# Half of the heads get q scaled on GpSimd, their maximum subtracted on TensorE and one exponential; the lists of pieces are rearranged

## The chip, the cores and the metric

One Trainium2 chip, a program on 8 of its cores. The metric is the device time of the slowest core in microseconds (us). Each core works on its own 640 tokens of a batch; nothing is exchanged between cores.

## The reference

A causal single-head attention with a LayerNorm comes first (4 x 1024 tokens, 128 wide). Then six layers follow, of which each does, with 16 heads of 64 and a local window of 32:

```python
t = shift_tokens(x); q, k, v = split(t @ Wqkv)            # per head
q, k = l2norm(q) * qs, l2norm(k) * ksc                    # then rotary tables with scales
sim  = einsum(q, [k of the window before, k of this one]) * 8   # masked to 32 back
x    = softmax(sim) @ v @ Wo + x
xn   = LayerNorm(shift_tokens(x)) * g + bln
x    = (a * gelu(gate)) @ W2 + b2 + x                     # a, gate = split(xn @ W1 + b1)
```

and a last residual with LayerNorm ends it.

## The kernel before

Each core holds 640 tokens as 5 tiles of 128; 6 layers make 30 tiles. The feed-forward part of a layer runs over three chunks, of 256, 256 and 128 tokens (A, B, C below). Every engine has one list of pieces, written out by hand at the end of its block; a loop over steps emits the list once for each step, and a piece is given its tile or chunk by the number subtracted (`at_tile(s - 34, values, 0)`). Only differences of these numbers within one list matter: they say how many tiles a piece runs ahead of another. Between engines there are only semaphores. So an instruction that waits holds up all that stands behind it in its engine's list.

For a tile T the pieces are, in the order of the data: `fetch` (ScalarE rounds x to xs_hi, VectorE makes xs_lo), `project_k`, `project_q`, `values` (TensorE), `square_k`, `square_q` (ScalarE), `rotate_*`, `sum_*`, `floor_*` (VectorE), `norm_k`, `norm_q` (GpSimd, the power -0.5 of the 16 sums of squares), `add_k`, `add_q` (GpSimd, the two halves of the rotation), `scale_k` (VectorE, k times its norm), `turn_k`, `turn_q` (TensorE transposes) and `copy_k`, `copy_q` (ScalarE). q stays unscaled: its norm `rn` goes in as the scale of the exponential. `scores` (L647) writes heads 0 to 7 into PSUM bank 4 and heads 8 to 15 into bank 5; `top` (L1088) takes the maximum per head, `bias` (L1094) makes minus maximum times norm, and `exps` (L887) runs eight exponentials of 128x64 for each half, one per head, since scale and bias are per head and row. Then `turn_p`, `copy_p`, `weigh` (L664, into banks 4 and 5 again), `share` (L1118, divides by the sums of `total` and `inverse`), `turn_o`, `copy_o`, `outputs`, `add_x`.

As `weigh` and `scores` use the same banks, scores of tile k wait for share of tile k-1, and weigh of tile k for the exponentials of tile k. The transposes and `values` take banks 6 and 7 in turn, each waiting for the copy out of the bank. Chunk pieces stand between: `shift`, `mean`, `centre`, `squares` (GpSimd), `variance`, `add_eps`, `deviation` (GpSimd), `diagonal`, `spread`, `normed`, `gain` (ScalarE), `low_part` (VectorE), `up`, `gates` (ScalarE, Gelu), `hidden`, `down`, `add_y`. Gelu and Exp use different tables of ScalarE, so each chunk brings two table loads. The weights of the next layer are rounded on ScalarE (`round_weights`) and their rest made on GpSimd (`split_weights`), one piece each for K, Q, W1 and V per layer.

TensorE's list before, with k the tile of `values`:

```python
values(k,0) down(k) values(k,1) mean(k+1) turn_q(k,0) project_k(k+1) variance(k+1) turn_p(k-1)
project_q(k+1,0) turn_k(k,0) spread(k+1) turn_k(k,1) project_q(k+1,1) weigh(k-1) turn_q(k,1)
up(k+1,0) up(k+1,1) scores(k,0) turn_o(k-1) scores(k,1) up(k+1,2) outputs(k-1)
```

Of the kernel before, what the change touches and what calls it, by code (L numbers as in the profile page):

```python
# [24 lines left out]
P = 128  # L25
# [31 lines left out]
def build(nc, t):  # L57
    ctx = ExitStack()
    with ctx:
# [55 lines left out]
        mx = sb("mx", [P, 2, HEADS])  # L115
        nb = sb("nb", [P, 2, HEADS])
# [78 lines left out]
        STEPS = range(-3, ALL + 86)  # L195
# [182 lines left out]
        with nc.Block() as block:  # L378
# [50 lines left out]
            def _(pool):  # L429
# [74 lines left out]
                for s in STEPS:  # L504
                    at_chunk(s - 54, squares)
                    at_chunk(s - 54, deviation)
                    at_tile(s - 55, norm_q)
                    at_weights(s - 54, split_weights, V_PIECE)
                    at_weights(s - 55, split_weights, K_PIECE)
                    at_chunk(s - 58, last_deviation)  # L510
                    at_tile(s - 54, add_k)
                    at_weights(s - 55, split_weights, Q_PIECE)
                    if s == -3:
                        rest_of_first()
                    at_tile(s - 54, add_q)
                    at_weights(s - 55, split_weights, W1_PIECE)
                    at_tile(s - 54, norm_k)

            @block.tensor
            def _(pe):  # L520
# [80 lines left out]
                def turn_q(T, j):  # L601
                    pe.wait_ge(q_added, T + 1)
# [44 lines left out]
                def scores(T, j):  # L647
# [14 lines left out]
                    mm.then_inc(s_done, 1)  # L662

# [76 lines left out]
                for s in STEPS:  # L740
                    at_tile(s - 34, values, 0)
                    at_chunk(s - 34, down)
                    at_tile(s - 34, values, 1)
                    at_chunk(s - 33, mean)
                    at_tile(s - 34, turn_q, 0)
                    at_tile(s - 33, project_k)
                    at_chunk(s - 33, variance)
                    at_tile(s - 35, turn_p, 0)
                    at_tile(s - 35, turn_p, 1)
                    at_tile(s - 33, project_q, 0)  # L750
                    at_chunk(s - 37, last_turn)
                    at_tile(s - 34, turn_k, 0)
                    at_chunk(s - 33, spread)
                    at_tile(s - 34, turn_k, 1)
                    at_tile(s - 33, project_q, 1)
                    at_tile(s - 35, weigh)
                    at_tile(s - 34, turn_q, 1)
                    at_chunk(s - 33, up, 0)
                    at_chunk(s - 33, up, 1)
                    at_tile(s - 34, scores, 0)  # L760
                    at_tile(s - 35, turn_o, 0)
                    at_tile(s - 35, turn_o, 1)
                    at_tile(s - 34, scores, 1)
                    at_chunk(s - 33, up, 2)
                    at_tile(s - 35, outputs)
                    if s == -3:
                        rest_of_first()

            @block.scalar
            def _(act):  # L770
# [21 lines left out]
                nc.scalar.copy(vnat[:, :, :].rearrange("p k c -> p (k c)"), banks(6, 2)).then_inc(s1_v, 1)  # L792
# [544 lines left out]
```

## Time and profile before

| | us |
|---|---|
| median of 3 runs (650.15 to 650.62) | 650.47 |
| the profiled execution | 648.95 |
| its span, slowest core (the cores lie at 643.1 to 647.1) | 647.1 |
| TensorE busy | 571.1 (88%) |
| VectorE busy | 513.5 (79%) |
| ScalarE busy | 521.0 (81%) |
| GpSimd busy | 410.2 (63%) |

Busy time counts instructions that work on data, not waits and not the issuing of DMAs. PE is TensorE's matmuls, PEld its weight loads beside them, DVE VectorE, ACT ScalarE, POOL GpSimd. Line numbers are those of the kernel before. The granted clock (PEclk) is a share of 2.4 GHz.

### The profile page before, as it was taken

How to read it: one execution, taken by the hardware profiler on the slowest of the kernel's cores; microseconds unless marked ns; L12 is line 12 of the kernel's file. 1: busy time of each engine (PE TensorE's matmuls, PEld its weight loads, DVE VectorE, ACT ScalarE, POOL GpSimd, SP SyncE). 2: the span in 40 equal slices, each digit the busy share in tenths (PEclk: the TensorE clock that was granted, in tenths of full speed). 3: DMA queues.
4: the chain of work that ended last, by engine and by line, in shares of the span. 5: the costliest groups of instructions: out<-in, count | busy, mean ns of one | idle time of the engine just before them, and what ended most of it. 6: DMA issues, size and time to landing. Idle time of an engine off the chain costs nothing.

```text
span 647.1 us, 18098 instructions; the slowest of 8 cores (643.1 to 647.1 us)
## 1 busy us (share of the span) xinstructions
PE 571.1 (88%) x6615; PEld 457.9 (71%) x6615; DVE 513.5 (79%) x932; ACT 521.0 (81%) x1115; POOL 410.2 (63%) x204
## 2 busy tenths in 40 slices
PE   5966799999998999999899999899999998998774
PEld 2644578778787777787687778687777786876663
DVE  0758988888897788988888988798988897988333
ACT  3614888989898989898989898999889888989621
POOL 7537777675785675875865876776776665755101
PEclk9978899999999999999999999999999999999985
DMA  8321434343433242433342432443332223221200
GB/s 224 90 83 42 103 84 104 78 104 88 120 96 81 75 108 68 123 96 78 88 110 71 124 82 72 110 102 101 96 90 47 66 67 92 67 68 36 49 1 21
DMA packets 34593, 55.11 MB, mean 85 GB/s; under 512 B 9806, under 2 KB 14156, under 8 KB 34508
## 3 DMA queue, kind: packets, MB, share of 16 engines
q1 hardware_dynamic: 31258, 50.45, 31.0%
q10 hardware_dynamic: 3250, 3.52, 2.1%
q8 instruction: 55, 0.90, 0.6%
q14 instruction: 30, 0.25, 0.1%
HBM read 22.14 MB, written 0.33 MB: 35 GB/s over the span
## 4 chain that ended last, share of the span: by engine, by line
PE 55%; ACT 18%; issue 11%; DVE 8%; POOL 6%; ACTq 1%; DMA 1%; SPq 0%; DVEq 0%; POOLq 0%
PE ps L598 14%; ACT prob L894 10%; PE ps L659 8%; PE ps L671 6%; PE ps L680 6%; POOL rn L472 4%; PE ps L619 3%; PE ps L620 3%; PE ps L621 3%; DVE on L1122 2%; PE ps L655 2%; PE ps L714 2%; ACT L894 2%; DVE t L1040 2%; PE ps L716 2%
## 5 line engine op out<-in xcount | busy, mean ns | idle before, releaser
L894 ACT ACTIVATE prob<-ps,nb,rn 128x64 f32<-128x64 f32 x480 | 148.9, 418 | 6.7 <-DVE nb L1100 6.0
L477 POOL TENSOR_TENSOR rn<-ss,half 128x16 f32<-128x16 f32 x30 | 87.2, 2906 | 35.1 <-DVE ss L1081 35.1
L485 POOL TENSOR_TENSOR t<-t 128x1024 f32<-128x1024 f32 x30 | 71.0, 2367 | 53.2 <-DVE t L1040 53.1
L472 POOL TENSOR_TENSOR rn<-ss,half 128x16 f32<-128x16 f32 x30 | 87.6, 2920 | 22.3 <-DVE ss L1077 21.3
L481 POOL TENSOR_TENSOR t<-t 128x1024 f32<-128x1024 f32 x30 | 72.7, 2422 | 38.3 <-DVE t L1040 38.3
L1036 DVE TENSOR_TENSOR t<-ps,rot 128x1024 f32<-128x1024 f32 x60 | 73.2, 1220 | 20.8 <-ACT sq L845 19.4
L598 PE MATMUL ps<-ident,t 128*128 128x128 f32 x480 | 72.8, 279 | 17.1 <-ACT vsb L874 9.3
L598 PEld LDWEIGHTS ps<-ident,t 128*128 128x128 f32 x480 | 54.0, 141 | 37.4 <-issue 24.4
L1040 DVE TENSOR_TENSOR t<-ps,rot 128x512 f32<-128x512 f32 x120 | 76.7, 681 | 0.0
L868 ACT COPY kpad<-ps 64x512 f32<-64x512 f32 x120 | 69.3, 577 | 2.5 <-PE ps L598 1.0
L659 PE MATMUL ps<-kpad,qT 128*32 128x128 f32 x1920 | 64.9, 276 | 0.0
L680 PE MATMUL ps<-oT,wo 128*128 128x128 f32 x480 | 60.5, 279 | 1.5 <-ACT oT L828 1.0
L619 PE MATMUL ps<-wqk_lo,xs_hi 128*128 128x512 f32 x120 | 57.0, 475 | 4.6 <-DVE xs_lo L1017 4.5
L671 PE MATMUL ps<-vbd,pT 128*32 128x128 f32 x1920 | 60.3, 279 | 0.7 <-DVE ysh L1159 0.7
L659 PEld LDWEIGHTS ps<-kpad,qT 128*32 128x32 f32 x1920 | 48.7, 109 | 16.3 <-issue 16.3
L671 PEld LDWEIGHTS ps<-vbd,pT 128*32 128x32 f32 x1920 | 52.1, 112 | 11.3 <-issue 10.3
L680 PEld LDWEIGHTS ps<-oT,wo 128*128 128x128 f32 x480 | 55.9, 192 | 5.3 <-issue 4.8
L1092 DVE TENSOR_REDUCE mx<-ps 128x8 f32<-128x512 f32 x60 | 41.3, 689 | 18.5 <-PE ps L659 18.5
L828 ACT COPY pT<-ps 128x512 f32<-128x512 f32 x60 | 33.5, 588 | 21.7 <-PE ps L598 15.6
L621 PE MATMUL ps<-wqk_hi,xs_hi 128*128 128x512 f32 x120 | 49.2, 410 | 0.0
L620 PE MATMUL ps<-wqk_hi,xs_lo 128*128 128x512 f32 x120 | 49.2, 410 | 0.0
L828 ACT COPY oT<-ps 128x512 f32<-128x512 f32 x60 | 32.7, 593 | 17.5 <-PE ps L598 17.5
(130 smaller groups left out, 1358.0 us busy)
## 6 DMA issues: line engine op xcount, KB each, us to landing
vbd<-vsb SPq DMA_DIRECT2D x480, 64.0 KB, 2.0
raw<-in_wqkv SPq DMA_DIRECT2D x18, 512.0 KB, 3.7
rot<-in_rot SPq DMA_DIRECT2D x6, 640.0 KB, 4.5
wo<-in_wo ACTq DMA_DIRECT2D x5, 512.0 KB, 4.2
raw<-in_w SPq DMA_DIRECT2D x6, 341.0 KB, 3.2
qk_sc<-in_qk_sc SPq DMA_DIRECT2D x6, 128.0 KB, 5.9
w<-in_w ACTq DMA_DIRECT2D x5, 128.0 KB
t<-in_xT SPq DMA_DIRECT2D x1, 512.0 KB, 4.1
```

What stands on the lines that cost most here:

```text
L472: nc.gpsimd.tensor_tensor(rn[:, T % 2, 1, :], ss[:, T % 2, 1, :], half[:, :], ALU.pow).then_inc(k_norm, 1)
L477: nc.gpsimd.tensor_tensor(rn[:, T % 2, 0, :], ss[:, T % 2, 0, :], half[:, :], ALU.pow).then_inc(q_norm, 1)
L481: nc.gpsimd.tensor_tensor(t1[:, 1, :], t1[:, 1, :], t2[:, 1, :], ALU.add).then_inc(k_added, 1)
L485: nc.gpsimd.tensor_tensor(t1[:, 0, :], t1[:, 0, :], t2[:, 0, :], ALU.add).then_inc(q_added, 1)
L598: mm = nc.tensor.transpose(ps[:, bank, m * P:(m + 1) * P], src[:, o:o + P], ident[:, :])
L619: nc.tensor.matmul(ps[:, bank, :], xs_hi[:, T % 2, :], lo, start=True, stop=False)
L659: mm = nc.tensor.matmul(ps[w * WIN:(w + 1) * WIN, 4 + j, (m % 4) * P:(m % 4 + 1) * P], qT[:, T % 2, m, w * WIN:(w + 1) * WIN], kpad[:, m, ...
L671: mm = nc.tensor.matmul(ps[w * WIN:(w + 1) * WIN, 4 + m // 4, (m % 4) * P:(m % 4 + 1) * P], pT[:, m, w * WIN:(w + 1) * WIN], vbd[:, T % 2, ...
L680: mm = nc.tensor.matmul(ps[:, 1, 0:P], wo[:, m, :], oT[:, m, :], start=(m == 0), stop=(m == PAIRS - 1))
L894: e = nc.scalar.activation(prob[:, n * DH:(n + 1) * DH], banks(4, 2)[:, n * DH:(n + 1) * DH], ACT.Exp, bias=nb[:, T % 2, n:n + 1], scale=r ...
L1036: nc.vector.tensor_tensor(by_head(t1[:, g, :]), src, cos, ALU.mult).then_inc(done, 1)
L1040: nc.vector.tensor_tensor(by_head(t2[:, g, :])[:, :, e:e + DH // 2], src[:, :, DH // 2 - e:DH - e], sin, ALU.mult).then_inc(done, 1)
```

## The change

Heads 8 to 15: `scale_q` multiplies their half of the added q by the norm on GpSimd, and `turn_q(T, 1)` waits for it (`q_ready`). `top(T, 1)` takes the negated maximum, rounded to fp32r, and a new TensorE piece `lower` adds it to bank 5 by a product with the identity. `exps(T, 1)` is then a single exponential of 128x512 without scale and bias. `bias` is left for heads 0 to 7 alone. An fp32r copy of the identity is made once. All lists are rearranged (weight pieces too).

```diff
+                def scale_q(T):
+                    pool.wait_ge(q_added, T + 1)
+                    pool.wait_ge(q_norm, T + 1)
+                    q = by_head(t1[:, 0, HALF * DH:])
+                    nc.gpsimd.tensor_tensor(q, q, per_head(rn[:, T % 2, 0, HALF:], HALF), ALU.mult).then_inc(q_ready, 1)
...
                 def turn_q(T, j):
-                    pe.wait_ge(q_added, T + 1)
+                    pe.wait_ge(q_ready if j else q_added, T + 1)
...
+                def lower(T):
+                    pe.wait_ge(top_ready, T + 1)
+                    nc.tensor.matmul(ps[:, 5, :], identr[:, :], per_head(nmax[:, T % 2, :], HALF), start=False, stop=True,
+                                     skip_group_check=True).then_inc(lowered, 1)
...
+                    if j:
+                        act.wait_ge(lowered, T + 1)
+                        nc.scalar.activation(prob[:, 512:1024], ps[:, 5, :], ACT.Exp).then_inc(exp_done, 1)
+                        return
...
+                    if h:
+                        nc.vector.tensor_reduce(nmax[:, T % 2, :], by_head(ps[:, 5, :]), AX.X, ALU.max, negate=True).then_inc(top_ready, 1)
```

The lists after, by the same reading (k is shifted so that one window of the prediction reads straight down):

```python
# TensorE
down(k) values(k,0) lower(k-1) values(k,1) mean(k+1) project_k(k+1) variance(k+1) turn_p(k-1)
project_q(k+1,0) turn_k(k,0) spread(k+1) turn_k(k,1) project_q(k+1,1) weigh(k-1) turn_q(k)
up(k+1,0) up(k+1,1) turn_o(k-1,0) scores(k,0) turn_o(k-1,1) up(k+1,2) scores(k,1) outputs(k-1)
# ScalarE
gates(k,0) copy_o(k-2) round K gates(k,1) gates(k,2) exps(k-1,0) fetch(k+1, three tiles in five) round W1 copy_v(k,0)
exps(k-1,1) next_ff round V, Q copy_p(k-1) square_k(k+1) copy_k(k,0) gain(k+1) copy_k(k,1)
square_q(k+1) copy_q(k,0) carry_k(k+1) copy_q(k,1)
# VectorE
rotate_q0(k) rotate_q1(k) top(k-1,0) sum_k(k) bias(k-1) floor_k(k) hidden(k) top(k-1,1) sum_q(k)
add_x(k-2) floor_q(k) add_y(k) shift(k+1) fetch(k+1) centre(k+1) copy_v(k,1) scale_k(k) add_eps(k+1)
total(k-1) next_rot diagonal(k+1) inverse(k-1) normed(k+1) rotate_k(k+1) low_part(k+1) share(k-1)
# GpSimd
norm_k(k) squares(k+1) deviation(k+1) norm_q(k) split W1 scale_q(k) split K, V, Q add_k(k+1) add_q(k+1)
```

In the list before, ScalarE had `copy_q(k,0)` and the first `copy_p` right behind the second `exps`, the DMAs of `next_ff` between the two `copy_p`, and rounded K and W1 ahead of the first `exps`; VectorE had the first `top` between `rotate_q0` and `rotate_q1`, and `bias` right behind `rotate_q1`.

## Rows read from the trace of the kernel before

**Rows 1.** The page: busy per engine, and the chain that ended last, by engine.

```profile
PE 571.1 (88%) x6615; PEld 457.9 (71%) x6615; DVE 513.5 (79%) x932; ACT 521.0 (81%) x1115; POOL 410.2 (63%) x204
PE 55%; ACT 18%; issue 11%; DVE 8%; POOL 6%; ACTq 1%; DMA 1%; SPq 0%; DVEq 0%; POOLq 0%
```

**Rows 2.** Windows between ends of share: start:end, length, busy (instructions) PE, PEld, DVE, ACT, POOL, PEclk.

```profile
302.95:322.40 19.45, 17.52 (x211) 13.64 (x209) 16.08 (x27) 18.90 (x41) 13.60 (x7) 1.00 0.29 72
322.40:340.12 17.72, 17.28 (x217) 14.49 (x218) 15.98 (x30) 15.06 (x34) 12.84 (x7) 1.00 0.45 107
340.12:359.49 19.37, 17.36 (x211) 13.65 (x209) 16.85 (x28) 18.79 (x41) 11.57 (x6) 1.00 0.39 106
359.49:376.36 16.87, 16.55 (x214) 13.89 (x214) 15.27 (x30) 13.69 (x32) 12.73 (x7) 1.00 0.36 90
376.36:397.12 20.76, 19.22 (x231) 15.72 (x231) 17.15 (x34) 19.00 (x40) 14.37 (x8) 1.00 0.37 93
```

**Rows 3.** ScalarE in the third window: start us, us, engine, line, operation.

```profile
342.83 1.05 ACT L332 CAST wqk_hi<-raw 128x1024 fp32r<-128x1024 f32 x1
...
346.66 2.48 ACT L894 ACTIVATE prob<-ps,nb,rn 128x64 f32<-128x64 f32 x8
...
350.13 2.48 ACT L894 ACTIVATE prob<-ps,nb,rn 128x64 f32<-128x64 f32 x8
```

**Rows 4.** TensorE around the transposes of probabilities, third to fifth window.

```profile
350.79 0.50 PE L619 MATMUL ps<-wqk_lo,xs_hi 128*128 128x512 f32 x1 [0.40 <-DVE xs_lo L1017]
...
352.66 1.20 PE L598 MATMUL ps<-ident,prob 128*128 128x128 f32 x8 [0.22 <-ACT prob L894]
...
366.69 0.63 PE L598 MATMUL ps<-ident,t 128*128 128x128 f32 x4
367.07 0.48 PE L619 MATMUL ps<-wqk_lo,xs_hi 128*128 128x512 f32 x1
367.39 0.39 PE L620 MATMUL ps<-wqk_hi,xs_lo 128*128 128x512 f32 x1
367.62 0.39 PE L621 MATMUL ps<-wqk_hi,xs_hi 128*128 128x512 f32 x1
...
368.99 0.38 PE L694 MATMUL ps<-mean_c,sqc 128*128 128x1 f32 x2 [0.28 <-POOL sqc L490]
369.23 1.07 PE L598 MATMUL ps<-ident,prob 128*128 128x128 f32 x8
...
388.85 1.20 PE L598 MATMUL ps<-ident,prob 128*128 128x128 f32 x8
```

**Rows 5.** The fifth window's second copy of probabilities, ScalarE.

```profile
391.36 0.59 ACT L828 COPY pT<-ps 128x512 f32<-128x512 f32 x1 [1.18 <-issue]
```

**Rows 6.** Groups by line and form: busy us, mean ns, idle before.

```profile
L485 POOL TENSOR_TENSOR t<-t 128x1024 f32<-128x1024 f32 x30 | 71.0, 2367 | 53.2 <-DVE t L1040 53.1
L339 POOL TENSOR_TENSOR w_lo<-raw,w_hi 128x682 fp32r<-128x682 f32 x6 | 9.9, 1643 | 0.0
L490 POOL TENSOR_TENSOR sqc<-xc 128x256 f32<-128x256 f32 x12 | 7.3, 612 | 13.4 <-DVE xc L1140 13.4
L477 POOL TENSOR_TENSOR rn<-ss,half 128x16 f32<-128x16 f32 x30 | 87.2, 2906 | 35.1 <-DVE ss L1081 35.1
L828 ACT COPY qT<-ps 128x512 f32<-128x512 f32 x60 | 36.4, 607 | 5.8 <-PE ps L598 5.1
L845 ACT ACTIVATE sq<-ps 128x1024 f32<-128x1024 f32 x30 | 31.1, 1035 | 4.5 <-PE ps L621 4.5
```

**Rows 7.** VectorE's floor_k beside GpSimd's split of W1, first layer.

```profile
121.52 0.89 DVE L1077 TENSOR_SCALAR ss<-ss 128x16 f32<-128x16 f32 x1
...
120.74 1.64 POOL L339 TENSOR_TENSOR w_lo<-raw,w_hi 128x682 fp32r<-128x682 f32 x1
```

**Rows 8.** The end of the fifth window: low_part on VectorE, gain on ScalarE, add_k on GpSimd.

```profile
395.26 0.41 DVE L1164 TENSOR_TENSOR xn_lo<-xn,xn_hi 128x256 fp32r<-128x256 f32 x1
...
394.48 0.59 ACT L906 ACTIVATE xn<-ysh,vec 128x256 f32<-128x256 f32 x1
...
395.43 2.50 POOL L481 TENSOR_TENSOR t<-t 128x1024 f32<-128x1024 f32 x1 [2.68 <-DVE t L1040]
```

More of the change, by code:

```diff
@@ L193, in build @@
         PIECE_STEP = {K_PIECE: -4, Q_PIECE: -3, W1_PIECE: -2, V_PIECE: 0}
-        STEPS = range(-3, ALL + 86)
+        STEPS = range(-3, ALL + 165)
         def tile_at(s, behind):
@@ L475, in norm_q @@
                     pool.wait_ge(q_low, T + 1)
+                    after(pool, q_ready, T - 1)
                     after(pool, exp_done, 2 * (T - 1))
@@ L740, in _ @@
                 for s in STEPS:
[L741 to L765, printed above, removed]
+                    at_chunk(s - 78, down)
+                    at_tile(s - 78, values, 0)
+                    at_tile(s - 79, lower)
+                    at_tile(s - 78, values, 1)
+                    at_chunk(s - 77, mean)
+                    at_tile(s - 77, project_k)
                     if s == -3:
                         rest_of_first()
+                    at_chunk(s - 77, variance)
@@ new lines, in _ @@
+                    at_tile(s - 79, turn_p, 0)
+                    at_tile(s - 79, turn_p, 1)
+                    at_chunk(s - 90, last_turn)
+                    at_tile(s - 77, project_q, 0)
+                    at_tile(s - 78, turn_k, 0)
+                    at_chunk(s - 77, spread)
+                    at_tile(s - 78, turn_k, 1)
+                    at_tile(s - 77, project_q, 1)
+                    at_tile(s - 79, weigh)
+                    at_tile(s - 78, turn_q, 0)
+                    at_tile(s - 78, turn_q, 1)
@@ L769, in _ @@
+                    at_chunk(s - 77, up, 0)
+                    at_chunk(s - 77, up, 1)
+                    at_tile(s - 79, turn_o, 0)
+                    at_tile(s - 78, scores, 0)
+                    at_tile(s - 79, turn_o, 1)
+                    at_chunk(s - 77, up, 2)
+                    at_tile(s - 78, scores, 1)
+                    at_tile(s - 79, outputs)
             @block.scalar
@@ new lines, in _ @@
+                    at_tile(s - 19, copy_p, 1)
+                    at_tile(s - 17, square_k)
+                    at_tile(s - 18, copy_k, 0)
+                    at_chunk(s - 17, gain)
+                    at_tile(s - 18, copy_k, 1)
+                    at_tile(s - 17, square_q)
+                    at_tile(s - 18, copy_q, 0)
+                    at_tile(s - 17, carry_k)
+                    at_tile(s - 20, next_wo)
+                    at_tile(s - 16, fetch_one_of, 1)
+                    at_tile(s - 18, copy_q, 1)
@@ L1217, in _ @@
-                    at_tile(s - 46, add_x)
-                    at_tile(s - 44, floor_k)
+                    at_tile(s - 101, sum_k)
+                    at_tile(s - 102, bias)
+                    at_tile(s - 101, floor_k)
+                    at_chunk(s - 101, hidden, 0)
+                    at_chunk(s - 101, hidden, 1)
+                    at_chunk(s - 101, hidden, 2)
+                    at_tile(s - 102, top, 1)
+                    at_tile(s - 101, sum_q)
+                    at_tile(s - 103, add_x)
@@ L1247, in first_token @@
+                    at_chunk(s - 100, normed)
+                    at_tile(s - 100, rotate_k0)
+                    at_tile(s - 100, rotate_k1)
+                    at_chunk(s - 100, low_part)
+                    at_tile(s - 102, share)
+                    at_tile(s - 100, rotate_q0)
+                    at_tile(s - 100, rotate_q1)
+                    at_tile(s - 101, top, 0)
 def first_token(half):
```

159 lines of the change are left out of this document (69 added, 90 removed).

## The prediction

> **What bounds it now.** Start with the page [rows 1]: TensorE is busy for 88% of the span and holds 55% of the chain that ended last, ScalarE 18%. That looks like a kernel bound by TensorE, but it is a mean, so I cut one layer at the place where tiles hand over: scores of tile k need banks 4 and 5, which are free once share of tile k-1 has ended. The stretch from one share's end to the next is a window, and five of them make a layer [rows 2]: 19.45, 17.72, 19.37, 16.87 and 20.76 us, 94.17 together. The reader should see two kinds. In windows 1, 3 and 5 ScalarE is busy for 18.90, 18.79 and 19.00 us, and the last issues DMAs for another 1.6; these carry Gelu, with two table loads each, and ScalarE nearly fills them. In windows 2 and 4 ScalarE has 2.7 and 3.2 us to spare, and TensorE fills 17.28 of 17.72 and 16.55 of 16.87. TensorE's clock is full throughout (1.00).
>
> The ScalarE rows of window 3 [rows 3] and the TensorE rows [rows 4] show the hand-over: the second set of exponentials ends at 350.13 + 2.48 = 352.61, and the transposes of the probabilities (turn_p) start at 352.66. In window 4 turn_p starts at 369.23, and nothing of ScalarE is named as its releaser. So the point to watch is turn_p's start after the share's end: 12.54 us in window 3, 9.74 in window 4, 12.49 in window 5. What follows it (other projections, weigh, share) takes 6.8 to 8.3 and has no exponential in it.
>
> **The parts.** *Exponentials.* Eight of 128x64 take 2.48 us [rows 3]. One of 128x512 does not occur; the nearest row is ScalarE's copy of 128x512 from PSUM at 0.607 [rows 6], which I take as 0.6; the square of 128x1024 at 1.035 [rows 6] is the upper bound and half of it the lower. ScalarE is relieved of 1.9 us per tile. In windows 2 and 4 that is worth nothing by itself, since TensorE comes to turn_p late anyway.
>
> *Subtraction on TensorE.* lower is a 512-column fp32r product; the step between such products is 367.62 - 367.39 = 0.23 us [rows 4], one at the head of a group shows 0.48. I take 0.25 a tile, on the path ahead of turn_p. It waits for the second top on VectorE; behind it in the list stand the other half of values, project_k and turn_p. From the new lists top ends some 5.5 to 7 us after the share, and TensorE (two scores, two turn_o, outputs, half of values) comes to lower at 6.2 to 9.3, so I cost this wait at nothing.
>
> *turn_q.* The first half stood ahead of project_k (367.07 - 366.69 = 0.38 us [rows 4]) and moves behind weigh, where TensorE waits for share. That takes 0.4 off the path to turn_p in each window. Copying q moves with it; scores are late by at most some 0.5, which the table loads cover in windows 1, 3, 5.
>
> *scale_q on GpSimd.* Half of 128x1024: between the products of 128x256 at 0.612 and 128x682 at 1.643 [rows 6], so 1.2 us; upper bound the power row, 2.906 for 16 elements. GpSimd has the room: 11.57 to 14.37 busy per window [rows 2]. It delays the second turn_q if norm_q comes late. In windows 2, 4, 5 norm_q follows deviation; set one behind the other at the durations of the rows, q is ready 0.7 us or so before TensorE asks. At 1.2 it costs nothing; at 2.9 it would cost 1.0 in three windows.
>
> *VectorE.* One bias of 0.16 goes. The first top waits behind both rotations, and bias behind sum_k, so nb is ready about 0.8 us later than now; in windows 1, 3, 5 the Exp table load ends later than that (exps start 346.66 - 340.12 = 6.5 after the share [rows 3]), in 2 and 4 the slack from the shorter second exponential pays for it.
>
> There is a catch on this side. floor_k takes 0.16 as a rule, but at 121.52 it took 0.89 and ended at 122.41, 0.03 after a GpSimd product that had run from 120.74 to 122.38 [rows 7]. The new order puts bias and floor_k (4.2 us after the share) into add_q, which runs 2.37 [rows 6] from the end of rotate_q1 at 2.4. I charge 0.5 us to VectorE per window from this row; in windows 2 and 4 it passes through shift and mean to turn_p, at 0.2 to 0.4, and in the others ScalarE's loads cover it. The Trainium skill (SBUF — State Buffer, "SBUF: two separate sides") has a rule for this: GpSimd and a VectorE operation with two SBUF inputs or in a two-port mode exclude each other for a whole instruction, whichever starts first. By it bias would be held as well, and more work on GpSimd means more such holds; the trace agrees in the row above.
>
> *Moved pieces.* Rounding K (1.05 [rows 3]) leaves the stretch ahead of the exponentials in window 3, but the copies of q that now stand ahead of the Gelu load put the exponentials back to about where they are, 6 to 6.6 us. The DMAs of next_ff, between the two copies of probabilities (1.18 idle [rows 5]), go ahead of both, where TensorE is not yet at turn_p. No DMA is added. SP's list is unchanged: its loads wait for the splits, which move by less than a window.
>
> **The sum per layer.** Window 3: exps 0 end at 9.0 at the latest, then two casts (0.65) and xs_lo on VectorE, project_k starts at 10.3 (now 350.79 - 340.12 = 10.67 [rows 4]) and takes 1.4; values, the 0.6 exponential and lower are done by 10.8. turn_p at 11.7 instead of 12.54: -0.85. The bound there is fetch, no longer the exponentials. Window 1 is alike, but rounding V now stands between the exponential and the copies: -0.75. Window 5: mean A waits for the first exponentials, variance for squares; turn_p at 12.0, -0.5, and the removed DMA gap, -0.8: -1.3. Window 4: -0.4 (turn_q) +0.25 (lower) -0.25 (most of the 0.28 that variance waits for GpSimd [rows 4]): -0.4. Window 2, with the same terms and an estimated 0.2 more for its larger chunk: -0.6. Together -3.9 us of 94.17. From the first share to the last there are 29 windows, 5.8 layers: -22.6. Head and tail I take as unchanged: the tile that starts the pipeline gains on ScalarE what scale_q adds, and at the end a last transpose moves behind the last chunk, within 0.3. The profiled execution (648.95) would take 626.3; the median of the runs is 1.5 above it, so **628 us**.
>
> **The rivals.** *More comes out.* If every stall goes, TensorE's own work sets the windows: busy time plus 0.25 per window, or ScalarE's less 1.9, whichever is more, gives 17.8, 17.5, 17.6, 16.8, 19.5, 89.2 in all, -5.0 per layer, -29: about 621. Busy time also contains the tails of groups that waited; adding up the steps between instructions instead I get some 87 per layer: -42, 609. For it: every list was set anew. Against it: fetch and project_k bind windows 1, 3 and 5.
>
> *Given back.* If fetch and project_k hold windows 1, 3, 5 where they are, and copies of q come too late for scores, only the DMA gap and part of turn_q are left: -0.8 per layer, -5: 645; with lower in full (0.48) in every window it is no change. For it: 10.67 against 10.3 is a narrow step. Against it: turn_p itself now comes 1.9 after project_k starts, and 1.4 would do.
>
> *Slower: low_part loses its race.* At the end of a window with a mean, rotate_k1 releases add_k on GpSimd, and low_part, which subtracts two SBUF tensors, stands next on VectorE, ahead of share. Today xn is ready at 394.48 + 0.59 = 395.07, low_part starts at 395.26, add_k at 395.43 [rows 8]: a margin of 0.2. Rotate_k1 comes earlier in the new order; if xn falls behind it by more than that, add_k starts first, and by the holding seen in [rows 7] low_part waits out its 2.4 us, and share with it. Three windows per layer, 18 in all, 2.3 each: +41, -23 of the rest, about 669. It would take all of the gain from the tenth hit on. Against it: ScalarE keeps square_k, copy_k, gain in that order, and rotate_k0 waits for the same square_k. By the page named above, the Trainium skill's SBUF — State Buffer, the wait would be the same and so the time.
>
> *Slower: q late on GpSimd.* scale_q at 2.9 costs 3.0 per layer, +17: 645; past 3.2 us it takes the whole gain.
>
> That the change does not do what it says is excluded by the diff: the eight exponentials are gone, whatever replaces them.
>
> **How the numbers follow.** Forecast, 616 to 640: 0.56. More comes out, 609 to 616: 0.17. Given back, 640 to 651: 0.14, a third of it at or below no change. Slower, by low_part or a late q: 0.13. A difference under 0.2% (1.3 us) cannot be told from none: faster 0.56 + 0.17 + 0.09 = 0.82, same 0.05, slower 0.13. The range 609 to 649 takes in the forecast, most of the first rival and most of the second, and the bounds of scale_q (+17) and lower (+7).
>
> **What would show it.** A row of one exponential of 128x512 near 0.6; scale_q near 1.2; the windows near 18.7, 17.1, 18.5, 16.5 and 19.5; turn_p released by project_k or xs_lo and not by exponentials in windows 1 and 3; floor_k of 0.5 or more in most tiles; copies of probabilities without the 1.18 gap. I am wrong if turn_p still starts 12.5 after the share in window 3, if low_part or share waits 2 us for GpSimd, or if TensorE is seen waiting for q_ready or for the second top.

## The result and the profile after

The changed kernel takes 691.25 us (median of 4 runs, 682.60 to 713.38) against 650.31 in the same job (649.68 to 650.62). The ratio is 1.0586, 95% interval 1.0523 to 1.065: it is slower, where 628 was forecast, and it lies outside the range of 609 to 649. The ratios here and below leave out executions in which one die ran markedly longer than the other at a lower granted clock, as the one of 713.38 did, while the medians are of all. The profiled execution took 690.1 us with a span of 688.2 on core 6; the spans of the cores lie between 671.7 and 688.2.

The page of core 6, as in [rows 1]: busy time, TensorE's granted clock in 40 slices, and the chain that ended last.

```profile
PE 597.9 (87%) x6615; PEld 492.1 (72%) x6645; DVE 548.8 (80%) x902; ACT 467.1 (68%) x906; POOL 448.1 (65%) x234
PEclk9988999999899988688878789999899999999985
PE 59%; DVE 18%; issue 14%; ACT 6%; POOL 1%; DMA 1%; SPq 0%; DVEq 0%; ACTq 0%; POOLq 0%
```

ScalarE lost 54 us of work and most of its share of the chain (18% to 6%), as it should. But VectorE's share went from 8% to 18%, its busy time rose by 35 us though it has 30 instructions fewer, and the clock fell below full in the middle of the span.

The windows show where. The columns are those of [rows 2]; the order is windows 4, 5, 1, 2, 3 of one layer on core 6, and then window 3 of a later layer, when no weights are left to prepare for K and Q.

```profile
182.26:198.64 16.38, 15.99 (x206) 13.21 (x208) 14.84 (x26) 10.73 (x24) 11.40 (x7) 1.00 0.26 70
198.64:217.72 19.08, 18.62 (x232) 15.84 (x233) 16.96 (x32) 16.29 (x34) 13.02 (x8) 1.00 0.37 94
217.72:239.80 22.08, 18.00 (x218) 14.69 (x217) 20.41 (x27) 18.93 (x36) 16.29 (x8) 1.00 0.30 76
239.80:258.02 18.22, 17.81 (x209) 14.84 (x211) 16.31 (x29) 12.60 (x25) 13.51 (x8) 0.90 0.44 107
258.02:284.89 26.87, 23.09 (x219) 18.88 (x219) 20.39 (x27) 17.12 (x34) 17.23 (x8) 0.73 0.32 85
...
572.59:591.62 19.03, 17.82 (x216) 14.51 (x216) 16.95 (x29) 16.76 (x34) 11.58 (x6) 1.00 0.25 59
```

Windows 4 and 5 came as forecast (16.5 and 19.5). Window 2 took 18.22 where 17.1 was forecast, window 1 took 22.08 where 18.7 was, window 3 took 26.87 where 18.5 was; in the last of these the granted clock was 0.73, and part of its length is that (window 3 of the next but one layer, at 0.86, took 25.26). The last row is the clue: the same window 3, with 6 instructions on GpSimd in place of 8, takes 19.03. The two that are missing are the splits of a coming layer's weights, K and Q.

TensorE in window 3 of the next but one layer (471.39 to 496.65), as in [rows 4]:

```profile
481.68 0.50 PE L629 MATMUL ps<-wqk_lo,xs_hi 128*128 128x512 f32 x1 [0.25 <-DVE xs_lo L1041]
...
483.18 1.03 PE L608 MATMUL ps<-ident,prob 128*128 128x128 f32 x8
...
489.49 1.97 PE L608 MATMUL ps<-ident,t 128*128 128x128 f32 x8 [4.58 <-DVE t L1110]
491.11 0.77 PE L629 MATMUL ps<-wqk_lo,xs_hi 128*128 128x512 f32 x1
491.68 0.63 PE L630 MATMUL ps<-wqk_hi,xs_lo 128*128 128x512 f32 x1
492.11 0.63 PE L631 MATMUL ps<-wqk_hi,xs_hi 128*128 128x512 f32 x1
```

Up to turn_p all is as predicted: project_k starts at 481.68 - 471.39 = 10.29 (forecast 10.3), turn_p at 483.18 - 471.39 = 11.79 (forecast 11.7). Then turn_k waits 4.58 us for scale_k, and behind that wait TensorE runs slow for a while: the eight transposes take 1.97 where 1.04 to 1.09 is usual, and the step between 512-column products is 0.43 (492.11 - 491.68) and no longer 0.23. The granted clock from 487 to 494 is 0.52, which is the 1.2 GHz level.

VectorE and GpSimd at the same place, then in window 1 of that layer:

```profile
482.77 1.01 DVE L1040 TENSOR_TENSOR xs_lo<-xT,xs_hi 64x128 fp32r<-64x128 f32 x1 [0.43 <-ACT xs_hi L839]
483.81 2.35 DVE L1041 TENSOR_TENSOR xs_lo<-xT,xs_hi 64x128 fp32r<-64x128 f32 x1
486.19 3.25 DVE L1110 TENSOR_TENSOR t<-t,rn 128x1024 f32<-128x1024 f32 x1
...
482.59 1.04 POOL L494 TENSOR_TENSOR t<-t,rn 128x512 f32<-128x512 f32 x1
483.59 4.76 POOL L341 TENSOR_TENSOR wqk_lo<-raw,wqk_hi 128x1024 fp32r<-128x1024 f32 x2
...
442.08 2.69 DVE L1110 TENSOR_TENSOR t<-t,rn 128x1024 f32<-128x1024 f32 x1
...
445.82 3.54 DVE L347 TENSOR_TENSOR rot<-rot,qk_sc 128x1280 f32<-128x1280 f32 x1
...
442.04 1.66 POOL L341 TENSOR_TENSOR w_lo<-raw,w_hi 128x682 fp32r<-128x682 f32 x1
443.64 2.03 POOL L494 TENSOR_TENSOR t<-t,rn 128x512 f32<-128x512 f32 x1
445.64 2.38 POOL L341 TENSOR_TENSOR wv_lo<-raw,wv_hi 128x1024 fp32r<-128x1024 f32 x1
```

The reader should lay the end times side by side. xs_lo (0.29 as a rule) ends at 483.78 behind scale_q's 483.63, its second half at 486.16 in the middle of the two splits, scale_k at 489.44, that is 1.09 after their end at 488.35, where it takes 1.22 alone. Each of these subtracts or multiplies two SBUF tensors, and each lasts until a GpSimd product gives way. In window 1 scale_k lies under the split of W1, scale_q (1.04 alone) takes 2.03 because scale_k came first, and scale_rot (1.85 on average in the kernel before) lies under the split of V and takes 3.54. It is the holding of [rows 7], on larger instructions. The Trainium skill (SBUF — State Buffer, "SBUF: two separate sides") calls the pair of SBUF ports that VectorE and GpSimd share an "exclusive lock", not a bandwidth split; these ends agree with it.

The groups of core 6 sum it up (busy us, mean ns | idle before); scale_k was 1223, scale_rot 1848, xs_lo's second half 290 and bias 159 ns in the kernel before:

```profile
L1110 DVE TENSOR_TENSOR t<-t,rn 128x1024 f32<-128x1024 f32 x30 | 51.8, 1727 | 0.9 <-POOL rn L474 0.5
L494 POOL TENSOR_TENSOR t<-t,rn 128x512 f32<-128x512 f32 x30 | 37.4, 1246 | 3.9 <-POOL rn L480 0.4
...
L347 DVE TENSOR_TENSOR rot<-rot,qk_sc 128x1280 f32<-128x1280 f32 x6 | 20.8, 3469 | 0.0
...
L913 ACT ACTIVATE prob<-ps 128x512 f32<-128x512 f32 x30 | 18.3, 611 | 0.5 <-PE ps L679 0.5
L1041 DVE TENSOR_TENSOR xs_lo<-xT,xs_hi 64x128 fp32r<-64x128 f32 x30 | 16.9, 565 | 0.9
L1126 DVE SCALAR_TENSOR_TENSOR nb<-mx,rn 128x8 f32<-128x8 f32 x30 | 14.5, 482 | 0.1
...
L679 PE MATMUL ps<-nmax,identr 128*128 128x512 f32 x30 | 11.9, 396 | 1.6 <-DVE nmax L1116 1.6
```

### The profile page after: what moved, and what is told of

Same layout as the page of the kernel before. It is cut to its first block, busy times and chain, and to the rows that moved or that the text cites. A ratio compares the mean times of both kernels' runs of the same rounds, so it can differ in the third digit from the quotient of the medians.

```text
span 688.2 us, 17892 instructions; the slowest of 8 cores (671.7 to 688.2 us)
## 1 busy us (share of the span) xinstructions
PE 604.7 (88%) x6645; PEld 492.9 (72%) x6645; DVE 548.7 (80%) x902; ACT 467.4 (68%) x906; POOL 447.9 (65%) x234
## 4 chain that ended last, share of the span: by engine, by line
PE 58%; DVE 18%; issue 14%; ACT 6%; POOL 1%; DMA 1%; SPq 0%; DVEq 0%; ACTq 0%; POOLq 0%
PE ps L608 13%; PE ps L669 7%; PE ps L689 6%; PE ps L698 6%; PE ps L629 4%; PE ps L631 4%; PE ps L630 4%; DVE rot L347 3%; DVE t L1110 2%; PE ps L743 2%; ACT prob L918 2%; DVE t L1064 2%; DVE xs_lo L1041 2%; PE ps L732 2%; PE ps L734 2%
## 5 line engine op out<-in xcount | busy, mean ns | idle before, releaser
L608 PE MATMUL ps<-ident,t 128*128 128x128 f32 x480 | 74.7, 295 | 18.2 <-DVE t L1110 17.6
L1060 DVE TENSOR_TENSOR t<-ps,rot 128x1024 f32<-128x1024 f32 x60 | 73.4, 1223 | 19.1 <-PE ps L608 12.8
L918 ACT ACTIVATE prob<-ps,nb,rn 128x64 f32<-128x64 f32 x240 | 74.2, 414 | 17.6 <-DVE nb L1126 17.4
L888 ACT COPY kpad<-ps 64x512 f32<-64x512 f32 x120 | 69.6, 580 | 21.3 <-PE ps L608 19.0
L608 PEld LDWEIGHTS ps<-ident,t 128*128 128x128 f32 x480 | 58.4, 150 | 33.6 <-DVE t L1110 21.8
L629 PE MATMUL ps<-wqk_lo,xs_hi 128*128 128x512 f32 x120 | 60.5, 504 | 11.5 <-DVE xs_lo L1041 11.4
L669 PE MATMUL ps<-kpad,qT 128*32 128x128 f32 x1920 | 70.1, 291 | 0.0
L669 PEld LDWEIGHTS ps<-kpad,qT 128*32 128x32 f32 x1920 | 52.6, 115 | 19.8 <-issue 19.4
L698 PE MATMUL ps<-oT,wo 128*128 128x128 f32 x480 | 64.1, 289 | 1.8 <-DMA wo<-in_wo 1.1
L689 PE MATMUL ps<-vbd,pT 128*32 128x128 f32 x1920 | 64.7, 292 | 0.7 <-DVE ysh L1185 0.7
L689 PEld LDWEIGHTS ps<-vbd,pT 128*32 128x32 f32 x1920 | 56.0, 118 | 12.7 <-issue 12.4
L608 PE MATMUL ps<-ident,on 128*128 128x128 f32 x240 | 41.3, 299 | 19.6 <-DVE on L1148 19.1
L1110 DVE TENSOR_TENSOR t<-t,rn 128x1024 f32<-128x1024 f32 x30 | 51.9, 1728 | 0.9 <-POOL rn L474 0.5
```

What stands on the lines that cost most here:

```text
L608: mm = nc.tensor.transpose(ps[:, bank, m * P:(m + 1) * P], src[:, o:o + P], ident[:, :])
L629: nc.tensor.matmul(ps[:, bank, :], xs_hi[:, T % 2, :], lo, start=True, stop=False)
L669: mm = nc.tensor.matmul(ps[w * WIN:(w + 1) * WIN, 4 + j, (m % 4) * P:(m % 4 + 1) * P], qT[:, T % 2, m, w * WIN:(w + 1) * WIN], kpad[:, m, ...
L689: mm = nc.tensor.matmul(ps[w * WIN:(w + 1) * WIN, 4 + m // 4, (m % 4) * P:(m % 4 + 1) * P], pT[:, m, w * WIN:(w + 1) * WIN], vbd[:, T % 2, ...
L698: mm = nc.tensor.matmul(ps[:, 1, 0:P], wo[:, m, :], oT[:, m, :], start=(m == 0), stop=(m == PAIRS - 1))
L918: e = nc.scalar.activation(prob[:, n * DH:(n + 1) * DH], ps[:, 4, n * DH:(n + 1) * DH], ACT.Exp, bias=nb[:, T % 2, n:n + 1], scale=rn[:, T ...
```

## The experiments

Theory A: the splits of coming weights hold VectorE's two-input pieces in windows 1 and 3, and all else of the loss follows from that. The rivals: another move in the lists, the new arithmetic, or TensorE's clock is the cause.

To compare kernels I use, beside the time, one stretch: from the end of the first share to the end of the last, the median over the eight cores of the profiled execution. It holds 29 windows. Before it is 539.1 us (537.9 to 540.5), after 571.9 (564.1 to 579.0). What is left is the head, whose median end is 79.8 before and 83.5 after, and a tail of about 26.

**e1: the splits held by a wait.** In the changed kernel, in `split`:

```diff
+            if l and k in (K_PIECE, Q_PIECE):
+                pool.wait_ge(k_ready, l * TILES - 3)
+            elif l and k == W1_PIECE:
+                pool.wait_ge(k_ready, l * TILES)
+            elif l:
+                pool.wait_ge(rot_ready, l + 1)
```

> The changed kernel with one wait more on GpSimd: the splits of K, Q and W1 for the next layer wait for scale_k of their window, that of V for the scaling of the rotary table. Nothing is left out. Theory A (the splits hold VectorE's operations with two SBUF inputs): windows 1 and 3 fall from 22.1 and 25.3 to about 18.5 and 19, scale_k takes 1.22 in all tiles, the scaling of the table 1.5, a layer about 91 us, the time 630 (622 to 640), faster than the kernel before. Theory B (the loss is TensorE's lower clock or late q and lower, and the long VectorE operations only fill time that is lost anyway): windows 1 and 3 stay within 1 us of 22 and 25 and the time within 1% of 691.

639.28 us, ratio 0.9826 (0.9809 to 0.9844) to the kernel before: a wait added, and 52 us less than the changed kernel. The stretch is 524.9 us, the clock 0.960 to 0.972 on every core (0.965 to 0.978 before, 0.898 to 0.947 after). The windows of one layer, order 4, 5, 1, 2, 3, core 1:

```profile
174.99:191.37 16.38, 16.19 (x208) 13.23 (x208) 14.84 (x26) 10.76 (x24) 13.19 (x8) 1.00 0.42 108
191.37:210.42 19.05, 18.72 (x233) 15.80 (x233) 16.95 (x32) 16.29 (x34) 13.03 (x8) 1.00 0.37 96
210.42:229.61 19.19, 18.14 (x219) 14.68 (x217) 17.52 (x27) 17.70 (x34) 15.97 (x8) 1.00 0.27 68
229.61:247.17 17.56, 17.27 (x213) 14.01 (x214) 16.21 (x29) 13.45 (x28) 13.81 (x8) 1.00 0.50 126
247.17:266.22 19.05, 17.96 (x218) 14.52 (x216) 16.96 (x29) 17.32 (x34) 15.29 (x8) 1.00 0.34 88
```

Windows 1 and 3 are down to 19.19 and 19.05, at full clock. One hold is left in window 3, and it is scale_q's:

```profile
258.55 1.01 DVE L1046 TENSOR_TENSOR xs_lo<-xT,xs_hi 64x128 fp32r<-64x128 f32 x1 [0.43 <-ACT xs_hi L845]
...
258.37 1.04 POOL L500 TENSOR_TENSOR t<-t,rn 128x512 f32<-128x512 f32 x1
...
261.19 0.98 PE L614 MATMUL ps<-ident,t 128*128 128x128 f32 x7 [0.51 <-DVE t L1116]
```

xs_lo gives its 0.73 on to scale_k, and TensorE waits 0.51 for that.

**e2: the splits replaced.** For layers 2 to 5 each split is replaced by a power of 8 or 13 columns, which keeps its place and its waits; the low parts of these layers' weights are left out (old ones stand in).

```diff
+            if l > 1:
+                n = 8 if k == W1_PIECE else 13
+                nc.gpsimd.tensor_tensor(lo[:, 0:n], ones[:, 0:n], half[:, 0:n], ALU.pow).then_inc(w_split, 1)
+                return
```

> The changed kernel, but in layers 2 to 5 each split on GpSimd is a power of 13 columns (8 for W1) in its place, so GpSimd is taken for about as long, with almost no data read; the low parts of those layers' weights are left as they were. Theory A: GpSimd's queue is as late as in the changed kernel, but VectorE is not held: scale_k 1.22, xs_lo 0.29, and windows 1 and 3 about 18.5 and 19 from the second layer on, in all about 632 (620 to 650). Theory A' (it is the length of GpSimd's queue that delays q, add_k and add_q, not the hold): windows 1 and 3 stay at 22 and 25, the time at 680 or more.

638.53 us, ratio 0.982 (0.9805 to 0.9836). On core 6 window 1 is 22.12 ahead of layer 1, where the splits are real, and 18.77 or 18.78 ahead of layers 2 to 5. The powers keep GpSimd busy for as long as the splits did or longer (2.48, 2.42, 1.64 and 3.68 us for K, Q, W1 and V). So it is the wide product that holds, not the place in the list nor that GpSimd is busy.

**e3 and e4: arithmetic and lists apart.** e3 has the lists of before with scale_q behind norm_q, lower behind down, one bias; e4 has the new lists with the old arithmetic.

```diff
# e3, against the kernel before (and the new functions)
                     at_tile(s - 55, norm_q)
+                    at_tile(s - 55, scale_q)
...
                     at_chunk(s - 34, down)
+                    at_tile(s - 35, lower)
...
# e4, against the kernel after (and the old functions)
-                    at_tile(s - 127, scale_q)
...
-                    at_tile(s - 79, lower)
...
+                    at_tile(s - 102, bias, 1)
```

> The lists of the kernel before, with scale_q right behind norm_q, lower behind down, and one bias: the new arithmetic alone. Theory A: the splits stand where they stood and hold nothing but floor_k, so ScalarE's relief counts: windows 1, 3 and 5 shorter by 0.5 to 1.5 us, 625 to 645 in all. Theory C (the new arithmetic itself costs, by q late on GpSimd or lower on TensorE): 650 to 670, with TensorE waiting for the second half of q or for the second top.

> The changed kernel's lists with the arithmetic of before: sixteen exponentials, no scale_q, no lower, the second bias right behind the second top. Theory A: splits run at the same place in the window, so K and Q still hold xs_lo and scale_k, and W1 and V the scaling of the table; windows 1 and 3 at 22 or more, and ScalarE is not relieved: 685 to 715. Theory C: without scale_q and lower the loss goes, 645 to 660.

e3: 647.71 us, 0.995 (0.9934 to 0.9966). e4: 681.44 us, 1.0471 (1.0443 to 1.0498), a stretch of 560.3 and a median first share at 89.0. Both miss what was expected, e3 by little, e4 in window 3 too. So the arithmetic alone is worth half a percent, and the lists alone lose most of what was lost. But e4 does not lose it in the same way. Some 9 us of it are the head. Its windows 1 take 21.9 with scale_rot at 3.502, which is the hold; its windows 3 take 20.6 with scale_k at 1.234 on average, and there ScalarE, which has sixteen exponentials again, casts late: on core 7 VectorE waits 2.26 us for the cast, and xs_lo starts 13.40 after the share (279.25 - 265.85), when K, which started at 11.47 (277.32 - 265.85), is nearly through. In the changed kernel xs_lo starts at 11.38 (482.77 - 471.39) and K, behind scale_q, at 12.20 (483.59 - 471.39), so that K and Q lie on the second xs_lo and on scale_k. The large holds of window 3 need both parts.

e3 shows one thing more. Two of its windows 5 on core 6 took 22.74 and 22.45 us, the others from the second layer on 20.06 (six such long ones on all eight cores). In the first of the two, on VectorE, GpSimd and ScalarE:

```profile
209.41 2.10 DVE L1190 TENSOR_TENSOR xn_lo<-xn,xn_hi 128x256 fp32r<-128x256 f32 x1 [0.60 <-ACT xn L930]
...
208.89 2.34 POOL L484 TENSOR_TENSOR t<-t 128x1024 f32<-128x1024 f32 x1 [1.12 <-DVE t L1064]
...
208.29 0.60 ACT L929 ACTIVATE xn_hi<-ysh,vec 128x256 fp32r<-128x256 f32 x1 [0.88 <-DMA vec<-in_vec]
```

That is the race of the prediction's last rival but one, lost: xn is late (a load of vec is), add_k starts first, low_part takes 2.10 in place of 0.41 and the window 2.4 more. In the changed kernel itself the race is never lost: low_part is 0.279 to 0.426 us in all its 18 places on every core.

**e13: the race made impossible**, by low_part ahead of rotate_k1 in e3.

```diff
-                    at_tile(s - 43, rotate_k1)
                     at_chunk(s - 43, low_part)
+                    at_tile(s - 43, rotate_k1)
```

> The kernel of e3 (new arithmetic on the lists of before), in which two of its windows 5 took 22.5 us rather than 20.06, and in these low_part took 2.10 us, beginning 0.5 us behind add_k on GpSimd: the rival of the prediction. Here low_part stands ahead of rotate_k1, which is what releases add_k, so that the race can't be lost. By the rival's account every window 5 is 20.0 to 20.5, low_part 0.4, and the time 641 to 645 where e3 took 647.7. If the two long windows had another cause, they stay.

659.19 us, 1.013 (1.0108 to 1.0152): a miss. On core 6 the 22.5 are gone and no low_part takes above 1.2 on any core, but every window with a mean pays: VectorE waits for xn all 18 times (11.4 us in all) with rotate_k1 behind it, windows 4 go from 17.0 to 18.2, windows 2 from 17.7 to 18.6, windows 5 from 20.06 to 20.9 or 21.2. On cores 1 and 3 one window 5 still took 22.84 and 22.86, on core 1 with low_part at 0.42, so that one has another cause, which is open. The account of the long windows of e3 stands, the cure was worse than the illness.

**e8: only K and Q held**, the first two of e1's waits.

```diff
+            if l and k in (K_PIECE, Q_PIECE):
+                pool.wait_ge(k_ready, l * TILES - 3)
```

> The changed kernel, with a wait for scale_k ahead of the splits of K and Q alone; those of W1 and V stay where they fall. Theory A, by the windows: window 3 falls from 26.9 to about 19.1, window 1 stays at 22.1, so that of the 52 us that all four waits took off some 35 to 42 are had: 649 to 656 us. If the loss came through TensorE's lower clock and not through the two windows, a partial cure would bring back either nearly all (640) or little (above 675).

670.60 us, 1.0268 (1.0219 to 1.0317). By windows it is what theory A says: on core 6, whose span is 649.7, window 3 is 19.05 and window 1 stays at 22.11. The time missed the 649 to 656: the granted clock lay at 0.81 on cores 0 and 1 for some 160 us from 432 on, on cores 4 and 5 for some 42 from 150 on, and their spans are 661.5 to 667.7; the other four, without such a stretch but for 16 to 20 us near the end on cores 6 and 7, have 649.7 to 654.4. The changed kernel has the same on cores 2, 3, 6 and 7 for some 160 us (on core 6 a layer from 284.89 to 394.05 at 0.79, 109.16 us in place of 102.6); e1 and e2 have it on none. Taking only cores without it, by the medians of their spans: 675.8 for the changed kernel (cores 0, 1, 4, 5), 652.8 here, 634.0 in e1. So the waits of K and Q in window 3 are worth 23 us, those of W1 and V in window 1, and in the window 2 behind it, another 19, and the rest of the slowest core's 688.2, some 12, came with the low stretch. What starts it is open.

**e5 and e6: moving norm_q.** sum_q and floor_q stand early in the new list of VectorE, which releases norm_q and the splits behind it early. e5 moves these two lines to the early place in the kernel before, e6 moves them back in the changed one.

```diff
# e6, against the kernel after
-                    at_tile(s - 101, sum_q)
...
-                    at_tile(s - 101, floor_q)
...
+                    at_tile(s - 101, sum_q)
                     at_tile(s - 101, scale_k)
                     at_chunk(s - 100, add_eps)
+                    at_tile(s - 101, floor_q)
```

> The kernel before, with sum_q and floor_q moved in VectorE's list from beside scale_k to behind floor_k, where the changed kernel has them; nothing else. Theory A (the split of a weight piece holds VectorE's two-SBUF-input pieces, and it is the place of floor_q that sends norm_q, and the splits listed behind it, into them): in the two windows of a layer that have no mean, the V split and the K split start some 5 us earlier and lie beside xs_lo or scale_k; one of these grows by 1.5 to 2.4 us, the two windows by about as much, five layers: 660 to 675 us. Theory B (the loss of the changed kernel came from other moves in its lists): sum_q and floor_q cost nothing there, 648 to 654 us, and no scale_k above 1.3.

> The changed kernel, with sum_q and floor_q moved back in VectorE's list to either side of scale_k, where the kernel before has them; no wait added. Theory A: norm_q, and with it the splits, comes behind scale_k again; windows 1 and 3 fall to 19 to 19.5 us as they did with splits held by a wait, scale_k is 1.23 as a rule, 636 to 644 us. If q then comes late for turn_q (norm_q 2.9, one split 2.4, scale_q 1.0 behind floor_q), the windows with a split ahead of scale_q are 1 to 2 us longer and the time is 645 to 655. Theory B: windows 1 and 3 stay above 21, 675 us or more.

e5: 676.13 us, 1.0397 (1.036 to 1.0435), just above the time expected and for another reason. V and K did not fall on anything: V waited up to 2.9 us for its rounding on ScalarE, which comes late in the old list, and window 1 is unchanged at 19.4. Windows 4 and 2 grew by 1.5 and 1.7, as sum_q pushes shift and fetch back, and `squares` on GpSimd takes 1.31 in place of 0.40 while scale_k runs. Windows 3 and 5 grew by some 0.5 each, which I did not trace. So e5 says nothing on theory A.

e6: 682.01 us, 1.0495 (1.0464 to 1.0525), a miss. Windows 1 and 3 did fall, to 19.6 and 19.5, but on core 1 windows 4 rose to 20.1 in most layers and windows 2 to between 20.3 and 21.4. The splits now fill the end of the window, add_k and add_q come behind them, and bias and floor_k meet add_k and add_q (VectorE, then GpSimd, window 4):

```profile
282.94 2.02 DVE L1126 SCALAR_TENSOR_TENSOR nb<-mx,rn 128x8 f32<-128x8 f32 x1
284.88 2.41 DVE L1101 TENSOR_SCALAR ss<-ss 128x16 f32<-128x16 f32 x1
...
277.93 4.70 POOL L341 TENSOR_TENSOR wqk_lo<-raw,wqk_hi 128x1024 fp32r<-128x1024 f32 x2
282.59 2.34 POOL L484 TENSOR_TENSOR t<-t 128x1024 f32<-128x1024 f32 x1
284.90 2.36 POOL L488 TENSOR_TENSOR t<-t 128x1024 f32<-128x1024 f32 x1
```

Pieces of 0.16 us wait 2 us each, the exponentials wait 3.08 for bias, and the hold has only moved. The early floor_q alone is thus not the mistake. e1 keeps it and is fast, as the splits then fit between scale_k and the share.

**e7: e6 with the splits spread** as in the kernel before (V and K ahead of add_k, Q a window later between add_k and add_q, W1 behind add_q).

```diff
# against e6
-                    at_weights(s - 128, split_weights, W1_PIECE)
...
-                    at_weights(s - 126, split_weights, Q_PIECE)
...
                     at_tile(s - 126, add_k)
+                    at_weights(s - 127, split_weights, Q_PIECE)
                     at_tile(s - 126, add_q)
+                    at_weights(s - 127, split_weights, W1_PIECE)
```

> The kernel of the run before this one, and the splits in GpSimd's list where the kernel before has them: V and K ahead of add_k, Q between add_k and add_q a window later, W1 behind add_q. Theory A: no split is left beside xs_lo, scale_k or scale_rot; scale_rot falls to about 1.85 us; no split stands ahead of scale_q; 632 to 640 us, and less than the run before. If the order of the splits doesn't matter once they start behind scale_k, the two agree within 2 us.

686.93 us, 1.0565 (1.0537 to 1.0592): a miss, with windows 1 at 22.8 to 24.2 and windows 4 at 18.6 to 19.0 in most layers. GpSimd and VectorE in one of these windows 1 (core 5):

```profile
333.50 1.66 POOL L341 TENSOR_TENSOR w_lo<-raw,w_hi 128x682 fp32r<-128x682 f32 x1 [5.66 <-ACT w_hi L334]
335.12 2.91 POOL L474 TENSOR_TENSOR rn<-ss,half 128x16 f32<-128x16 f32 x1
...
338.13 1.23 DVE L1110 TENSOR_TENSOR t<-t,rn 128x1024 f32<-128x1024 f32 x1 [2.88 <-POOL rn L474]
```

Scale_k is not held here, it is late. The split of W1 stands ahead of norm_k in GpSimd's list and waits for its rounding, which the new list of ScalarE has later; norm_k starts only behind it, and scale_k waits for norm_k. It is the same in five layers on every core (waits of 5.65 to 5.70 and 2.9 us). In window 4 bias is held again (2.02 in place of 0.16, beside add_q). So the old places of the splits are good only in the old lists, and a split does harm by what queues behind it as well as by the hold.

**e9: three holds of e1 taken out.** scale_q waits for scale_k, and the W1 split stands behind it and waits for scale_rot.

```diff
                     pool.wait_ge(q_norm, T + 1)
+                    pool.wait_ge(k_ready, T + 1)
...
-            elif l and k == W1_PIECE:
-                pool.wait_ge(k_ready, l * TILES)
...
-                    at_weights(s - 128, split_weights, W1_PIECE)
                     at_tile(s - 127, scale_q)
+                    at_weights(s - 128, split_weights, W1_PIECE)
```

> The kernel of e1 (splits held by a wait), in which three holds are left: scale_q on GpSimd beside xs_lo in window 3 (1.01 us in place of 0.28, after which TensorE waits 0.51 us for scale_k), the W1 split beside scale_rot, scale_rot beside scale_q in window 1. Here scale_q waits for scale_k, and the W1 split stands behind scale_q and waits for scale_rot. Theory A: scale_rot falls to about 1.5, windows 1 and 3 to 18.4 to 18.7 us, ten windows by 0.5 to 0.7 us each: 632 to 636 us. If what is left in windows 1 and 3 is not a hold but the chain of ScalarE and TensorE, no change: 638 to 640. If q now comes late for turn_q in the windows with a mean, 641 or more.

643.92 us, 0.9881 (0.9854 to 0.9908): right in windows 1 and 3, which came to 18.61 and 18.32 (core 2), wrong in the time. Window 2 rose to between 19.0 and 21.3 in four layers, over all cores, window 4 to 17.1. In window 4 the splits end later, add_k and add_q behind them come later, and bias, which meets add_q, takes 1.50 us, where e1 has 0.82. In window 2, VectorE's copy of v and SP's queue:

```profile
334.18 0.69 DVE L1137 COPY vsb<-ps 128x512 f32<-128x512 f32 x1 [2.35 <-DMA vbd<-vsb]
...
321.43 11.33 SPq L413 DMA_DIRECT2D vbd<-vsb  x16
```

A later split of W1 makes SP wait with the next load, which needs its buffer (55.5 us in four places, 45.6 in e1). Behind that load in SP's list stand the 16 moves of v, 11.33 us of issuing, and VectorE waits for the last of them.

**e10: the second tile's xs_lo first**, against e9, for the head. Tile 1's xs_lo goes ahead of sum_k, once.

```diff
+                    at_tile(s - 100, fetch_second)
                     at_tile(s - 101, sum_k)
```

> The kernel of the run before this one, and, for tile 1 of layer 0 alone, xs_lo ahead of sum_k in VectorE's list. Theory: the first share ends at about 86 us in every kernel with the new lists and at 80.4 in the kernel before, as sum_k, sum_q and floor_q (3.7 us with its hold) stand ahead of xs_lo, TensorE idles 6.5 us and then runs at half its clock. Then the first share ends 2 to 4 us earlier, the windows stay, and the time is 2 to 4 us under the run before: 629 to 633. If the head is set by something else, it moves by less than 1 us.

643.86 us, 0.9895 (0.9875 to 0.9914), no change; the median first share ends at 82.7 (83.2 in e9). A miss, and again by a hold: moved out from behind sum_k, xs_lo now meets add_q.

```profile
52.63 2.32 DVE L1046 TENSOR_TENSOR xs_lo<-xT,xs_hi 64x128 fp32r<-64x128 f32 x1
```

**e12: one split put onto scale_k in the kernel before**, nothing else changed.

```diff
+            if l and k == K_PIECE:
+                pool.wait_ge(xs_ready, 2 * (l * TILES - 3) + 1)
...
+                    at_weights(s - 55, split_weights, K_PIECE)
                     at_tile(s - 55, norm_q)
...
-                    at_weights(s - 55, split_weights, K_PIECE)
```

> The kernel before, arithmetic and lists as they were, but for one piece: the split of K stands ahead of norm_q in GpSimd's list and waits for the first xs_lo of its window, so that it starts when norm_k ends, some 1.3 us ahead of scale_k, and not behind norm_q. Theory A (the hold has its price in the kernel before too): scale_k of the third window takes 2.0 to 2.4 us in place of 1.22, TensorE waits 0.6 to 1.0 us at turn_k, the third window is longer by as much in five layers: 653 to 656 us. If a hold of this size is taken up by the slack around it, scale_k grows and the time stays within 1 us of 650; if scale_k stays at 1.22, splits don't hold it, and theory A is wrong.

652.62 us, 1.003 (1.0016 to 1.0043). VectorE and GpSimd:

```profile
354.75 2.07 DVE L1088 TENSOR_TENSOR t<-t,rn 128x1024 f32<-128x1024 f32 x1
...
353.36 2.38 POOL L341 TENSOR_TENSOR wqk_lo<-raw,wqk_hi 128x1024 fp32r<-128x1024 f32 x1
```

scale_k is held by 0.85 us, as expected. TensorE waits 0.20 at turn_k, where 0.6 to 1.0 was expected, the third window grows from 19.37 to 19.78, and four such windows make 1.6 of the 2 us. Half of this small hold is taken up by slack; the 4.58 of the changed kernel is not.

## Why the prediction was wrong, point by point

*The terms that it summed.* Most held. The exponential takes 0.611 (0.6 forecast), lower steps by 0.21 (480.56 - 480.35) and waits for its top 1.6 us in all, once in 30 places, scale_q takes 1.04 when nothing holds it (1.2). Turn_p comes 11.79 after the share in window 3 (11.7), released by no exponential. Windows 4 and 5 are 16.38 and 19.08 (16.5, 19.5), and the 1.18 before the second copy is gone with the move of next_ff. The 0.5 us charged for holds on VectorE was too much: bias takes 0.48 on average, 0.32 more than before, and floor_k, expected at 0.5 or more in most tiles, takes above 0.3 once in 30.

*The step that failed* is under "Moved pieces": "SP's list is unchanged: its loads wait for the splits, which move by less than a window." The splits were looked at for the loads behind them, and their move was costed at nothing. Those of K, Q and V are 128x1024 products of 2.4 us, that of W1 takes 1.65. In the kernel before, window 3 shows scale_k, share and the split of K:

```profile
352.63 1.22 DVE L1086 TENSOR_TENSOR t<-t,rn 128x1024 f32<-128x1024 f32 x1
...
358.25 1.23 DVE L1122 TENSOR_TENSOR on<-ps,rden 128x1024 f32<-128x1024 f32 x1
...
356.88 2.38 POOL L339 TENSOR_TENSOR wqk_lo<-raw,wqk_hi 128x1024 fp32r<-128x1024 f32 x1
```

K stands there 16.8 us after the share, beside rotations and share, which read PSUM and are not held; the new lists put it at 12.2, and Q with it, beside xs_lo and scale_k. The holding was known from [rows 7], yet the sum charged it to bias and floor_k alone, and a rival to low_part. With the rows of before, the miss could have been worked out: two products of 2.37 [rows 6] behind norm_q and scale_q (2.9 and 1.2) once floor_q is done, against xs_lo and scale_k at 10 to 13 us after the share.

*What it cost.* Over forecast, window 1 is +3.4 and window 3 +6.8 (25.26), of which a part is TensorE's clock after the wait of 4.58; in the layer of the table, at a granted clock of 0.73, window 3 is +8.4. e1 and e2 take it back, 691.25 to 639.

*The second step that failed*: "Head and tail I take as unchanged." The tail is (25.9 on core 0 in both, 644.9 - 619.0 and 635.0 - 609.1). The head is not: the median first share ends at 83.1 in e1 against 79.8 before, 3.3 us. In the new list sum_k, sum_q and floor_q stand between the rotations and xs_lo of tile 1. That these make the whole of it is not shown, as e10 did not move it.

*What is left of the forecast.* Without the large holds the stretch of 29 windows is 14.2 us shorter than before (539.1 to 524.9), where 22.6 was forecast: 63%. Less the head, that is the 11 us of e1. Windows 1, 3, 4 and 5 each come to the forecast in some kernel (18.6 and 18.3 in e9, 16.4 and 19.05 in e1), but no kernel has all of them: what takes the last hold out of windows 1 and 3 delays something else.

*The rivals.* The time lies above all of them. Low_part's race was not lost here; its mechanism is real and costs 2.4 a time, as e3 shows. Late q is not seen in the changed kernel: TensorE waits nowhere for scale_q. The rival on the slower side was the right mechanism at the wrong piece.

*Left open*: what starts the long stretches at a clock of about 0.8, which the profiled executions of the changed kernel and of e8 have on some cores, what sets the head, and the two long windows of e13.

The best version found is e1, 639.28 us, 1.7% below the kernel before.

## What to carry to other kernels

Where GpSimd and VectorE both work on SBUF, a list has to keep their two-input pieces apart as it keeps dependent ones in order: mark on the trace which of VectorE's pieces read two SBUF tensors, and see for each GpSimd piece that moves, however idle its own engine, what it will stand beside. A piece that nobody waits for, such as the split of a coming weight, can cost most, as nothing in the dependencies says where it may not go; a wait that pins it to a harmless place (e1) made 52 us of difference. And check what queues behind that wait: in e9 it was SP's load and 16 DMAs, in e7 norm_k.

## What the runs showed that was not expected

- A hold works both ways. Scale_q took 2.03 in place of 1.04 behind scale_k, and in e5 squares took 1.31 in place of 0.40.
- A reduction that reads one SBUF tensor is not held: den takes 1.21 from 444.70 on, beside scale_q and the V split, as it does elsewhere, and sum_k 1.21 beside K and Q in e6. Floor_k, a scalar operation on one tensor of 128x16, is held: 2.41 in place of 0.16.
- The power of 128x16 on GpSimd, 2.9 us long, does not hold VectorE: in e1 xs_lo took its 0.28 and 0.29 at 256.79 and 257.11, inside norm_q (255.32 to 258.23), and in the same way no xs_lo inside a norm took above 0.29 on any core there, in the kernel before or in the changed one. So this long GpSimd instruction on few elements is a harmless neighbour. By the Trainium skill (SBUF — State Buffer, "SBUF: two separate sides") whichever starts first has the pair for the whole instruction; here the trace differs, and the measurement decides.
- A wait of 4.58 us on TensorE cost more than itself: what followed ran at the 1.2 GHz level, eight transposes in 1.97 and not 1.09.
